# Moving one recurrence ahead of the one-hot rows, and its buffers into the up projection's tiles

## The chip, the cores and the metric

The program runs on one core of one Trainium2 chip. The metric is the device time of one execution in microseconds (us); the median of three timed runs of the kernel before is 1087.49 us (1087.26 to 1087.87). One further execution was recorded by the hardware profiler. Five engines appear in it: PE (TensorE, matrix products; its weight loads are listed as PEld), DVE (VectorE), ACT (ScalarE), POOL (GpSimd) and SP (SyncE, which issues transfers). They run side by side and wait for each other only through semaphores.

## The reference, cut to what matters

The model has two layers over 2 x 1024 tokens of width 128. The first layer adds a bidirectional Mamba block and a memory with learned keys (top 8 of 1024 cells for each of 8 heads). The second layer normalises the result and adds two things: a linear recurrence over time, and a mixture of experts (4 usable experts, the best 2 of each token, 704 hidden columns each). The change touches the recurrence of the second layer:

```
xh = sqrt(1 - a_expit**2) * (x @ W_x + b_x)
gate_x = sigmoid(xh @ W_gx + b_gx)
gate_a = sigmoid(xh @ W_ga + b_ga)
a = gate_a * a_expit
h = a * h + sqrt(1 - a**2) * (gate_x * xh)     # one step in time, for each of 128 channels
out = (dx + h @ W_o + b_o) / 2
```

The experts compute `silu(x @ w1) * (x @ w3) @ w2`, weighted with the two best gates.

## The kernel before, in words

The first half of the span, up to about 523 us, is the Mamba block. The rest, `memory_and_second_layer`, handles the memory of layer one and all of layer two in four steps (`STEPS`) of 512 tokens, each written as one `chunk(j, n, n2)` per engine. Step j finishes the memory for its tokens and then does layer two for them; between these it prepares the memory of step n = j + 1 (one-hot matrices that scatter the chosen weights) and the key search of step n2 = j + 2. In step 2 there is no n2, in step 3 neither n nor n2. The order of every engine is written out by hand, so an instruction that waits holds up all that stands behind it on its engine.

What one step does, as far as the change touches it:

- PE scatters the memory's weights (L1459), mixes the values (`mixed`, L1468), multiplies for the next memory's gates (`dense`, L1435), and projects the normalised tokens to the recurrence's input and its two gates (L1515 to L1521).
- PE then computes the expert gate's logits (L1525) and the tokens' part of the recurrence's output (L1530, L1531), and transposes the next memory's weights (`turn`, L1442).
- The up projection follows, `hidden`, L1477: 22 tiles in two halves of 11 (`TILES`), each half followed by `outputs` (L1494, L1496). Tile i can start when ACT has read tile i - 2.
- ACT evicts each up tile: Silu into `hid` (L983) and a copy (L984). Tile i waits until GpSimd has finished tile i - 2. GpSimd multiplies the two (L914, `hidden`). Then, after its 22 products, GpSimd makes its half of the next step's weighted one-hot columns (`weighted`, L933); DVE makes the other half (L1222, L1230).
- ACT computes the two gates with Sigmoid (L1009). Between the halves of the up projection it does the Exp of the expert gate (L1015) and the root of the recurrence: a Square of the gate (L1017) and a Sqrt (L1019). When it changes from one function to another it may need a table load, which the profile shows as an instruction of its own.
- DVE makes the one-hot columns (two pieces, L1202 with output `cw`), multiplies gate and input (`gated`, L1267), makes the one-hot rows (`rows`: 16 pieces, L1202 with output `rone`) and its half of the weighted columns. Then come the recurrence (`recur`, L1271 to L1282, ending in a scan along time into `hT`) and the expert gate's selection (`gate`, L1287 to L1319). `add_up` (L1326) adds the experts' outputs, `find` (L1075, L1082) searches the keys of step n2 in scores that PE leaves in PSUM (`similar`, L1428). The first `find` can run early; the second needs scores that PE makes after the last up tile.

The recurrence's four buffers share memory with others: `xh` and `root` are one buffer with `ev` (evicted scatter sums), `gx` and `ga` lie in `sm` (their totals).

Of the kernel before, what the change touches and what calls it, by code (L numbers as in the profile page):

```python
# [11 lines left out]
ALU = mybir.AluOpType  # L12
ACT = mybir.ActivationFunctionType
# [730 lines left out]
TILES = 2 * FULL + 1  # L744
HT = XP * TILES
EARLY = 3
RPIECE = 16
WPIECE = 64
MARKS = 2 * TG + 2
# [4 lines left out]
def memory_and_second_layer(nc, io, t, m):  # L754
# [5 lines left out]
    with ExitStack() as ctx:  # L760
# [3 lines left out]
        def sem(name):  # L764
            return ctx.enter_context(nc.semaphore(name))
# [43 lines left out]
        a_col = sb("a_col", [P, 1])  # L809
# [22 lines left out]
        hid = sb("hid", [P, TILES, CH])  # L832
        ev = sb("ev", [RR, 2, 2, CC, SLOTS])
        sm = sb("sm", [RR, NSM, 2, CC, SLOTS])
        x2 = hid[:, 0].rearrange("p (n d) -> p n d", d=D)
        xh = root = ev[:].rearrange("r a b c s -> r (a b c s)")
        gx, ga = (sm[:, 2 * k:2 * k + 2].rearrange("r a b c s -> r (a b c s)") for k in range(2))

        sim = [ctx.enter_context(nc.psum_tensor(f"sim{i}", [P, CH], F32)) for i in range(2)]
        trps = ctx.enter_context(nc.psum_tensor("trps", [P, 2, PAIRS, P], F32))  # L840
# [20 lines left out]
        a_ok, asq_ok, coef_ok = sem("a_ok"), sem("asq_ok"), sem("coef_ok")  # L861
        link_ok, var_ok, sd_ok, x2_ok, x2_mm, x2T_ok = (sem(n) for n in ("l1_link", "l1_var", "l1_sd", "x2_ok", "x2_mm", "x2T_ok"))
        lg_mm, lg_ok, exp_ok = sem("lg_mm"), sem("lg_ok"), sem("exp_ok")
        gx_ok = sem("gx_ok")
        xh_mm, xh_ok, gate_mm, gate_ok, sq_ok, root_ok, h_ok = (
            sem(n) for n in ("xh_mm", "xh_ok", "gate_mm", "gate_ok", "sq_ok", "root_ok", "h_ok"))
        h1_mm, silu_ok, hid_ok, y_mm, acc_ok, at_mm, fin_ok = (
# [5 lines left out]
        with nc.Block() as block:  # L873
# [69 lines left out]
            @block.scalar  # L943
            def _(act):
                def normed(n):

                    xv = t["xnT"][:, bass.ds(CH * n, CH)].rearrange("d (g p) -> d g p", p=P)
                    nc.scalar.activation(xb[:], xv, ACT.Identity, bias=bsc[:, 1:2], scale=bsc[:, 0:1]).then_inc(xb_ok, 1)

                def dense(n, first, last):  # L950

                    for c in range(first, last):
                        act.wait_ge(g_mm, CC * n + c + 1)
                        nc.scalar.activation(gg[:, c].rearrange("r g p -> r (g p)"), gbank[c % 3], ACT.Gelu).then_inc(g_ok, 1)

                def evictions(j):

                    for k in range(SB):
                        act.wait_ge(s_mm, SB * j + k + 1)
                        if k >= 2:  # L960
                            act.wait_ge(sum_ok, SB * j + k - 1)
                        nc.scalar.activation(ev[:, k % 2], sps[k % 2][:, 0], ACT.Copy).then_inc(ev_ok, 1)  # L962

                def exponentials(n):
                    act.wait_ge(sc_ok, n + 1)
                    nc.scalar.activation(wsm[:], wsm[:], ACT.Exp).then_inc(ex_ok, 1)

                def weights(n):

                    act.wait_ge(tr_ok, n + 1)  # L970
                    wT = trps[:, 1].rearrange("p a t -> p (a t)")
                    act.wait_ge(ei_ok, n + 1)
                    nc.scalar.activation(wr, wT, ACT.Copy, scale=WSCALE).then_inc(hi_ok, 1)
                    act.wait_ge(hi_ok, 2 * n + 1)
                    nc.scalar.activation(wp[:, 0], wr[:, :, None].to_broadcast([P, PAIRS * P, 2]), ACT.Copy).then_inc(hi_ok, 1)

                def hidden(j, first, last):

                    for i in range(first, last):
                        act.wait_ge(h1_mm, HT * j + i + 1)  # L980
                        if i >= 2:
                            act.wait_ge(hid_ok, HT * j + i - 1)
                        nc.scalar.activation(hid[:, i % TILES], hbank[i % 2][0], ACT.Silu)  # L983
                        nc.scalar.activation(h3[:, i % 2], hbank[i % 2][1], ACT.Copy).then_inc(silu_ok, 1)  # L984

                def chunk(j, n, n2):

                    if n2 is not None:
                        act.wait_ge(sim_ok, TG * n2)
                        normed(n2)  # L990
                    evictions(j)
                    if n is not None:
                        exponentials(n)
                    act.wait_ge(var_ok, j + 1)
                    nc.scalar.activation(rstd[:], rstd[:], ACT.Sqrt).then_inc(sd_ok, 1)
                    if n is not None:
                        act.wait_ge(o_mm, j + 1)
                        dense(n, 0, GA)
                    act.wait_ge(x2_mm, j + 1)
                    nc.scalar.activation(x2T[:], sim[0][:], ACT.Copy).then_inc(x2T_ok, 1)  # L1000
                    if n is not None:
                        dense(n, GA, GB)
                    act.wait_ge(xh_mm, j + 1)
                    nc.scalar.activation(xh, hps[0][:], ACT.Copy, scale=coef[:, 0:1]).then_inc(xh_ok, 1)
                    if n is not None:
                        dense(n, GB, CC)
                    for k, (gate, bank) in enumerate(((gx, hps[1][:]), (ga, yps[:].rearrange("p n d -> p (n d)")))):
                        act.wait_ge(gate_mm, 2 * j + k + 1)
                        nc.scalar.activation(gate, bank, ACT.Sigmoid, bias=bg[:, k:k + 1]).then_inc(gate_ok, 1)  # L1009
                    hidden(j, 0, EARLY)  # L1010
                    if n is not None:
                        weights(n)
                    hidden(j, EARLY, TILES)
                    act.wait_ge(lg_ok, j + 1)
                    nc.scalar.activation(w8[:, :, 0:XE], w8[:, :, 0:XE], ACT.Exp).then_inc(exp_ok, 1)  # L1015
                    act.wait_ge(gx_ok, j + 1)
                    nc.scalar.activation(root, ga, ACT.Square, scale=a_col[:, 0:1]).then_inc(sq_ok, 1)  # L1017
                    act.wait_ge(sq_ok, j + 1)
                    nc.scalar.activation(root, root, ACT.Sqrt, scale=-1.0, bias=1.0).then_inc(root_ok, 1)  # L1019
                    hidden(j, TILES, HT)  # L1020
                    act.wait_ge(hid_ok, HT * (j + 1))

                act.wait_ge(bn_ok, 1)
                nc.scalar.activation(bsc[:, 0:1], bsc[:, 0:1], ACT.Sqrt).then_inc(bsd_ok, 1)
                act.wait_ge(weff_mm, 1)
                nc.scalar.activation(weff[:], sim[0][:], ACT.Copy).then_inc(weff_ok, 1)
                act.wait_ge(bsc_ok, 1)
                normed(0)
                act.wait_ge(w_in, W_ALL)
                nc.scalar.activation(a_col[:], a_col[:], ACT.Sigmoid).then_inc(a_ok, 1)  # L1030
                dense(0, 0, CC)
                act.wait_ge(asq_ok, 1)
                nc.scalar.activation(coef[:], coef[:], ACT.Sqrt).then_inc(coef_ok, 1)
                act.wait_ge(coef_ok, 1)
                exponentials(0)
                weights(0)
                act.wait_ge(sim_ok, TG)
                normed(1)
                for j in range(STEPS):
                    chunk(j, j + 1 if j + 1 < STEPS else None, j + 2 if j + 2 < STEPS else None)  # L1040

            @block.vector
            def _(dve):
# [217 lines left out]
                    after()  # L1261
                    nc.vector.tensor_tensor(w8[:, :, 0:XE], lg, z_col[:, :, None].to_broadcast([P, TG, XE]), ALU.subtract).then_inc(lg_ok, 1)

                def gated(j):

                    dve.wait_ge(gate_ok, 2 * j + 2)
                    nc.vector.tensor_tensor(gx, gx, xh, ALU.mult).then_inc(gx_ok, 1)  # L1267

                def recur(j, link, after):

                    nc.vector.tensor_tensor(carry[:], hT[:, CH - 1:CH], follows[:, bass.ds(j, 1)], ALU.mult)  # L1271
                    dve.wait_ge(gx_ok, j + 1)
                    dve.wait_ge(sq_ok, j + 1)
                    link(nc.vector.tensor_scalar(ga, ga, a_col[:, 0:1], None, ALU.mult))
                    after()
                    dve.wait_ge(root_ok, j + 1)
                    link(nc.vector.tensor_tensor(root, root, gx, ALU.mult))
                    after()
                    link(nc.vector.scalar_tensor_tensor(out=root[:, 0:1], in0=ga[:, 0:1], scalar=carry[:], in1=root[:, 0:1],
                                                        op0=ALU.mult, op1=ALU.add))  # L1280
                    after()
                    nc.vector.tensor_tensor_scan(hT[:], ga, root, 0.0, ALU.mult, ALU.add).then_inc(h_ok, 1)  # L1282
# [54 lines left out]
                def chunk(j, n, n2):  # L1337

                    made, made2 = [NUMBER_LINKS], [0]
                    link, after = links(j, link_ok, [LINKS], made2)  # L1340
# [9 lines left out]
                    if n is not None:  # L1350
                        indices(n, made)
                        columns(n, made)
                    gated(j)
                    if n is not None:
                        rows(0, PAIRS * P)
                        weighted(n, made)
                    recur(j, link, after)
                    gate(j, link, after)
                    add_up(j, 0)
                    add_up(j, 1)  # L1360
# [326 lines left out]
```

## Time and profile before

| | |
|---|---|
| median of the timed runs | 1087.49 us (1087.26 to 1087.87) |
| profiled execution: its time | 1088.3 us |
| profiled execution: its span | 1086.5 us |
| busy share of the span: PE, DVE, ACT, POOL | 79%, 76%, 58%, 49% |
| mean granted clock of TensorE | 0.898 of full speed |
| steps 0 to 3 of the second half | about 628, 744, 862 and 970 us to the end |

The span runs from the first to the last recorded instruction; the execution's time is 1.8 us longer. An engine's busy share is a mean over stages with different limits. In the second half the stages alternate: for some of them DVE works without a gap, for others PE does. A row of the timeline gives start and duration of one instruction or a merged run of them, with the idle time ahead of it and what ended that in brackets. An instruction's duration there includes time in which it has been dispatched but waits for a resource.

### The profile page before, as it was taken

Reading aid. Unit: us, or ns where it says so; the run is one execution under the profiler, and the core shown is the slowest. Engines: PE = TensorE matmul, PEld = TensorE weight load, DVE = VectorE, ACT = ScalarE, POOL = GpSimd, SP = SyncE. Lnnn points to the kernel's source line nnn. Section 1 sums busy time; section 2 is a strip of 40 time slices with the busy share of each in tenths; the row PEclk is TensorE's granted clock in tenths of the full one; section 3 lists DMA queues with packets and bytes.
Section 4 is the critical chain, followed back from the end, with each engine's and each line's share of the span. In section 5 each row is a group of like instructions: output and inputs, shape, how many; then the busy total and the mean of one; then the engine's idle time right before and its main releaser. Section 6 shows DMA issues by size and latency. Waiting matters only on the chain.

```text
span 1086.5 us, 14053 instructions
## 1 busy us (share of the span) xinstructions
PE 855.2 (79%) x4736; PEld 500.2 (46%) x4736; DVE 824.1 (76%) x2200; ACT 625.6 (58%) x1118; POOL 533.9 (49%) x314
## 2 busy tenths in 40 slices
PE   2777738889888889877432179997999889997998
PEld 2223324444444444437310064656645654675565
DVE  5566548999999999974489969998798979932021
ACT  4366779999999999945120026442464146522452
POOL 0022207999998998970000242584084526561332
PEclk9888858999999999999565579999899999997799
DMA  3124224244153251200700000000000000000000
GB/s 86 41 95 142 80 81 113 59 113 121 49 126 97 59 136 39 60 0 21 290 1 0 1 2 1 1 1 23 1 0 1 22 2 0 1 22 2 0 1 11
DMA packets 22002, 51.55 MB, mean 47 GB/s; under 512 B 3903, under 2 KB 10978, under 8 KB 21546
## 3 DMA queue, kind: packets, MB, share of 16 engines
q1 hardware_dynamic: 21929, 50.66, 15.8%
q8 instruction: 37, 0.61, 0.2%
q14 instruction: 36, 0.29, 0.1%
HBM read 39.90 MB, written 10.75 MB: 47 GB/s over the span
## 4 chain that ended last, share of the span: by engine, by line
PE 27%; DVE 19%; ACT 2%; POOL 2%; issue 1%; DMA 0%; SPq 0%; DVEq 0%; ACTq 0%
PE hps L1477 5%; DVE rone L1202 4%; PE sps L1477 4%; DVE i L1082 4%; PE yps L1468 3%; PE sim L1496 2%; PE yps L1496 2%; DVE s L1075 2%; POOL hid L914 2%; PE sps L1435 2%; PE sps L1459 1%; DVE sm L1143 1%; ACT ev L962 1%; PE yps L1494 1%; PE sim L1494 1%
## 5 line engine op out<-in xcount | busy, mean ns | idle before, releaser
L625 POOL TENSOR_TENSOR hc<-hst,cb 128x1024 f32<-128x1024 f32 x128 | 300.0, 2372 | 50.9 <-DVE hst L587 49.8
L587 DVE TENSOR_TENSOR_SCAN hst<-dA,dbx 128x1024 f32<-128x1024 f32 x128 | 286.0, 2271 | 8.0 <-ACT dA L569 5.3
L914 POOL TENSOR_TENSOR hid<-hid,h 128x512 f32<-128x512 f32 x88 | 139.9, 1601 | 198.1 <-ACT h L984 197.9
L558 ACT ACTIVATE prod<-uT,BT 128x256 f32<-128x256 f32 x442 | 188.4, 494 | 3.3 <-PE dbx L507 2.9
L507 PEld LDWEIGHTS dbx<-ident,prod 128*128 128x128 f32 x1024 | 112.6, 143 | 147.8 <-DVE hst L587 90.6
L507 PE MATMUL dbx<-ident,prod 128*128 128x128 f32 x1024 | 142.3, 283 | 41.1 <-DVE hst L587 27.0
L569 ACT ACTIVATE dA<-dtr,Au 128x1024 f32<-128x1024 f32 x128 | 145.4, 1137 | 1.2 <-DVE hst L587 1.0
L531 PE MATMUL yps<-hc,red 128*64 128x512 f32 x512 | 139.1, 623 | 3.4 <-POOL hc L625 3.4
L1202 DVE TENSOR_TENSOR rone<-ecell,iota_r 128x2048 f16<-128x2048 f16 x64 | 104.0, 1698 | 0.0
L1477 PE MATMUL hps<-x2T,w 128*128 128x512 f32 x176 | 87.0, 618 | 1.0 <-ACT h L984 0.9
L1477 PE MATMUL sps<-x2T,w 128*128 128x512 f32 x176 | 84.3, 601 | 0.7 <-ACT h L984 0.7
L933 POOL TENSOR_TENSOR cw<-cw,wp 128x1024 f16<-128x1024 f16 x16 | 30.3, 1921 | 86.1 <-DVE cw L1230 86.1
L190 POOL TENSOR_TENSOR u_t<-dt_t,xc 128x1024 f32<-128x1024 f32 x6 | 16.7, 2799 | 112.4 <-DVE dt_t L347 112.4
L962 ACT ACTIVATE ev<-sps 128x256 f32<-128x256 f32 x64 | 24.5, 383 | 81.6 <-PE sps L1459 79.8
L922 POOL TENSOR_TENSOR gg<-sm,gg 128x256 f32<-128x256 f32 x64 | 45.6, 729 | 48.5 <-DVE sm L1143 48.4
L1459 PE MATMUL sps<-cw,rone 128*128 128x32 f16 x1024 | 41.4, 200 | 27.9 <-DVE sm L1143 27.8
L983 ACT ACTIVATE hid<-sps 128x512 f32<-128x512 f32 x44 | 26.3, 597 | 62.1 <-PE sps L1477 53.0
L1477 PEld LDWEIGHTS hps<-x2T,w 128*128 128x128 f32 x176 | 33.6, 196 | 44.7 <-issue 31.3
L1477 PEld LDWEIGHTS sps<-x2T,w 128*128 128x128 f32 x176 | 33.5, 194 | 44.0 <-issue 30.7
L983 ACT ACTIVATE hid<-hps 128x512 f32<-128x512 f32 x44 | 26.3, 598 | 46.4 <-PE hps L1477 36.3
L1459 PEld LDWEIGHTS sps<-cw,rone 128*128 128x128 f16 x1024 | 36.3, 103 | 34.3 <-DVE sm L1143 31.9
L1496 PE MATMUL yps<-w,hid 128*128 128x128 f32 x320 | 44.2, 285 | 0.0
(241 smaller groups left out, 1418.4 us busy)
## 6 DMA issues: line engine op xcount, KB each, us to landing
cb<-scr_c SPq DMA_DIRECT2D x64, 256.0 KB, 4.0
dtr<-scr_dt SPq DMA_DIRECT2D x32, 256.0 KB, 5.5
scr_xc<-xc SPq DMA_DIRECT2D x8, 512.0 KB, 3.6
scr_dt<-dt_t SPq DMA_DIRECT2D x8, 512.0 KB, 4.6
xch<-scr_xc SPq DMA_DIRECT2D x8, 512.0 KB, 4.6
w<-w_dram SPq DMA_DIRECT2D x1, 2816.0 KB
w<-w_dram SPq DMA_DIRECT2D x1, 1408.0 KB
scr_x<-x SPq DMA_DIRECT2D x2, 512.0 KB, 3.2
```

The source lines that it names most:

```text
L507: last = nc.tensor.transpose(dbx[k % 2][:, n * P:(n + 1) * P], prod[:, g % NP, n, q].rearrange("t i e -> t (i e)"), t["ident"][:])
L531: last = nc.tensor.matmul(yps[q // 2][E64 * j:E64 * j + E64, cols], m["red"][:], hc[:, (k + j) % NHC, cols], start=False, stop=(p == NPAIR ...
L558: ins = nc.scalar.activation(out, u_, ACT.Copy, scale=b_)
L569: nc.scalar.activation(dA[:, k % NA], m["dtr"][:, q], ACT.Exp, scale=m["Au"][:, u, QE * p + q:QE * p + q + 1]).then_inc(dA_ok, 1)
L587: nc.vector.tensor_tensor_scan(hst[:, k % NH], dA[:, k % NA], dbx[k % 2][:], 0.0, ALU.mult, ALU.add).then_inc(scan_ok, 1)
L625: nc.gpsimd.tensor_tensor(hc[:, k % NHC], hst[:, k % NH], cb[:, g % NC_], ALU.mult).then_inc(hc_ok, 1)
L914: nc.gpsimd.tensor_tensor(h, h, h3[:, i % 2], ALU.mult).then_inc(hid_ok, 1)
L983: nc.scalar.activation(hid[:, i % TILES], hbank[i % 2][0], ACT.Silu)
L1202: return nc.vector.tensor_tensor(out, idx[:, t0:t1, None, :].to_broadcast([P, t1 - t0, half, 2]), iota_r[:, 0:cols].rearrange("p (c x) -> ...
L1459: last = nc.tensor.matmul(sps[k % 2][:, :, :, :, s].rearrange("r w b c -> r (w b c)"), rone[:, tok], cw[:, tok].rearrange("p w c -> p (w c ...
L1477: ins = nc.tensor.matmul(hbank[i % 2][w], w13[:, w, p, k * P:(k + 1) * P], x2T[:], start=True, stop=True)
L1496: last = nc.tensor.matmul(ybank[q][:, g], hid[:, k, blk], w2[:, p, k], start=False, stop=(k == tile0 + FULL - 1))
```

## The change

The four buffers move into tiles 7 to 10 of `hid` (`LRU_TILE` = 11 - 4 = 7). These tiles are free from the end of one step's second half until the eighth up tile of the next, so ACT now waits ahead of tile 7 of the first half until the step's scan is done (`h_ok`). ACT does Square and Sqrt directly after the two Sigmoids, ahead of the first up tile. DVE does the product of gate and input and the whole recurrence directly after the one-hot columns, ahead of the rows. The semaphore `gx_ok` is gone. GpSimd's part of the code does not change.

```
+LRU_TILE = TILES - 4
-        xh = root = ev[:].rearrange("r a b c s -> r (a b c s)")
-        gx, ga = (sm[:, 2 * k:2 * k + 2].rearrange("r a b c s -> r (a b c s)") for k in range(2))
+        xh, gx, ga, root = (hid[:, LRU_TILE + k] for k in range(4))
...
                     for i in range(first, last):
                         act.wait_ge(h1_mm, HT * j + i + 1)
+                        if i == LRU_TILE:
+                            act.wait_ge(h_ok, j + 1)
...
+                    act.wait_ge(gate_ok, 2 * j + 2)
+                    nc.scalar.activation(root, ga, ACT.Square, scale=a_col[:, 0:1]).then_inc(sq_ok, 1)
+                    act.wait_ge(sq_ok, j + 1)
+                    nc.scalar.activation(root, root, ACT.Sqrt, scale=-1.0, bias=1.0).then_inc(root_ok, 1)
                     hidden(j, 0, EARLY)
                     if n is not None:
                         weights(n)
                     hidden(j, EARLY, TILES)
                     act.wait_ge(lg_ok, j + 1)
                     nc.scalar.activation(w8[:, :, 0:XE], w8[:, :, 0:XE], ACT.Exp).then_inc(exp_ok, 1)
-                    act.wait_ge(gx_ok, j + 1)
-                    nc.scalar.activation(root, ga, ACT.Square, scale=a_col[:, 0:1]).then_inc(sq_ok, 1)
-                    act.wait_ge(sq_ok, j + 1)
-                    nc.scalar.activation(root, root, ACT.Sqrt, scale=-1.0, bias=1.0).then_inc(root_ok, 1)
                     hidden(j, TILES, HT)
...
-                def gated(j):
-
+                def recur(j, link, after):
+
+                    nc.vector.tensor_tensor(carry[:], hT[:, CH - 1:CH], follows[:, bass.ds(j, 1)], ALU.mult)
                     dve.wait_ge(gate_ok, 2 * j + 2)
-                    nc.vector.tensor_tensor(gx, gx, xh, ALU.mult).then_inc(gx_ok, 1)
-
-                def recur(j, link, after):
-
-                    nc.vector.tensor_tensor(carry[:], hT[:, CH - 1:CH], follows[:, bass.ds(j, 1)], ALU.mult)
-                    dve.wait_ge(gx_ok, j + 1)
+                    nc.vector.tensor_tensor(gx, gx, xh, ALU.mult)
                     dve.wait_ge(sq_ok, j + 1)
                     link(nc.vector.tensor_scalar(ga, ga, a_col[:, 0:1], None, ALU.mult))
...
-                    gated(j)
+                    recur(j, link, after)
                     if n is not None:
                         rows(0, PAIRS * P)
                         weighted(n, made)
-                    recur(j, link, after)
                     gate(j, link, after)
```

## Rows read from the trace of the kernel before

**Rows 1.** The page: the chain that ended last, shares by engine.
```profile
PE 27%; DVE 19%; ACT 2%; POOL 2%; issue 1%; DMA 0%; SPq 0%; DVEq 0%; ACTq 0%
```

**Rows 2.** The chain in order of time: start us, us, what.
```profile
586.48 18.16 DVE rone L1202 x16
...
675.96 27.81 DVE rone L1202 x16
...
725.33 1.58 DVE s L1075 x16
...
767.66 0.88 DVE stats L1240 x4
...
794.11 10.78 POOL hid L914 x5
...
808.51 1.31 PE yps L1496 x10
...
842.70 1.58 DVE s L1075 x16
...
884.93 0.88 DVE stats L1240 x4
...
922.38 1.31 PE yps L1496 x10
```

**Rows 3.** Timeline of ACT in step 0: start, us, line, output<-input, [idle before <-releaser].
```profile
666.89 0.68 ACT L1009 ACTIVATE sm<-yps,bg 128x512 f32<-128x512 f32 x1
...
670.72 0.60 ACT L983 ACTIVATE hid<-hps 128x512 f32<-128x512 f32 x1 [1.85 <-PE hps L1477]
...
683.80 0.60 ACT L983 ACTIVATE hid<-sps 128x512 f32<-128x512 f32 x1 [1.12 <-POOL hid L914]
...
692.95 0.71 ACT L1017 ACTIVATE ev<-sm,a_col 128x512 f32<-128x512 f32 x1
693.67 1.28 ACT L1019 ACT_TABLE_LOAD   x1
694.96 0.63 ACT L1019 ACTIVATE ev<-ev 128x512 f32<-128x512 f32 x1
```

**Rows 4.** The same of steps 1 and 3: ACT's first up tile.
```profile
789.11 0.60 ACT L983 ACTIVATE hid<-hps 128x512 f32<-128x512 f32 x1 [4.69 <-PE hps L1477]
...
1017.09 0.60 ACT L983 ACTIVATE hid<-hps 128x512 f32<-128x512 f32 x1 [8.92 <-PE hps L1477]
```

**Rows 5.** Timeline of DVE in step 0.
```profile
674.20 1.76 DVE L1267 TENSOR_TENSOR sm<-sm,ev 128x512 f32<-128x512 f32 x1
...
704.41 3.57 DVE L1230 TENSOR_TENSOR cw<-cw,wp 128x1024 f16<-128x1024 f16 x4
707.90 1.22 DVE L1271 TENSOR_TENSOR carry<-hT,follows 128x1 f32<-128x1 f32 x1
...
712.62 0.16 DVE L1287 TENSOR_REDUCE z_col<-w 128x4 f32<-128x32 f32 x1
```

**Rows 6.** L1202 and L914 in 674 to 700 us: count, ns min/median/max, first and last start.
```profile
L1202 DVE TENSOR_TENSOR rone<-ecell,iota_r x13: 1209/2282/2286, 675.9 to 699.2; 128x2048 f16<-128x2048 f16 x13
...
L914 POOL TENSOR_TENSOR hid<-hid,h x10: 1726/2244/2247, 673.6 to 692.5; 128x512 f32<-128x512 f32 x10
```

**Rows 7.** Timeline of DVE in step 3, where GpSimd is idle.
```profile
1007.98 0.68 DVE L1267 TENSOR_TENSOR sm<-sm,ev 128x512 f32<-128x512 f32 x1
1008.58 0.15 DVE L1271 TENSOR_TENSOR carry<-hT,follows 128x1 f32<-128x1 f32 x1
...
1041.26 1.22 DVE L1282 TENSOR_TENSOR_SCAN hT<-sm,ev 128x512 f32<-128x512 f32 x1
```

**Rows 8.** Timeline of PE in step 0: the scores of the second and third search.
```profile
722.53 1.88 PE L1428 MATMUL hps<-weff,xb 128*128 128x512 f32 x4
```

**Rows 9.** Stretches of steps 1 and 3: busy us of PE, PEld, DVE, ACT, POOL, clock, DMA.
```profile
783.00:789.00 6.00, 6.00 (x14) 3.39 (x14) 3.19 (x7) 1.41 (x2) 0.00 (x0) 0.50 0.00 0
...
1007.00:1017.00 10.00, 10.00 (x25) 6.14 (x25) 1.01 (x4) 1.17 (x1) 0.00 (x0) 0.50 0.00 0
```

More of the change, by code:

```diff
@@ L863, in memory_and_second_layer @@
         lg_mm, lg_ok, exp_ok = sem("lg_mm"), sem("lg_ok"), sem("exp_ok")
-        gx_ok = sem("gx_ok")
         xh_mm, xh_ok, gate_mm, gate_ok, sq_ok, root_ok, h_ok = (
@@ L1262, in logits @@
                     nc.vector.tensor_tensor(w8[:, :, 0:XE], lg, z_col[:, :, None].to_broadcast([P, TG, XE]), ALU.subtract).then_inc(lg_ok, 1)
-                def gated(j):
-                    dve.wait_ge(gate_ok, 2 * j + 2)
-                    nc.vector.tensor_tensor(gx, gx, xh, ALU.mult).then_inc(gx_ok, 1)
                 def recur(j, link, after):
                     nc.vector.tensor_tensor(carry[:], hT[:, CH - 1:CH], follows[:, bass.ds(j, 1)], ALU.mult)
-                    dve.wait_ge(gx_ok, j + 1)
+                    dve.wait_ge(gate_ok, 2 * j + 2)
+                    nc.vector.tensor_tensor(gx, gx, xh, ALU.mult)
                     dve.wait_ge(sq_ok, j + 1)
```

## The prediction

> **What bounds the kernel now.** I read the chain of waits first, by engine and then in order of time, and after it the timelines of the four steps engine by engine. By engine the chain lies mostly on PE and DVE, with little on GpSimd and ACT [rows 1]; in order of time one sees that the limit changes from step to step. In step 0 DVE works without a gap from the one-hot columns to the end of the key search, and the rows alone hold 27.81 us [rows 2]. In step 1 DVE ends its work of that stage early: the second search begins at 842.70, when PE's scores come, so PE bounds the step, and in the first half of its up projection PE waits for GpSimd through ACT (five products in 10.78 us) [rows 2]. Step 2 has no key search and is PE's in the same way; step 3 has only PE's path.
>
> The second thing to see is that DVE's rows and GpSimd's products take turns. The same 16 rows take 18.16 us in the prelude, where GpSimd is idle, and 27.81 us in step 0 [rows 2], where most single ones show 2.28 us [rows 6]. From 675.96 on, nine products still follow, the last from 692.5 to 694.7 [rows 6], so one product costs DVE (27.81 - 18.16) / 9 = 1.07 us. A row alone is 18.16 / 16 = 1.13, a turn of both 2.2. Small two-input instructions pay as well: the carry, one element per partition, takes 1.22 us beside GpSimd and 0.15 without [rows 5, 7].
>
> **ACT's part.** Square 0.71, a table load 1.28 and Sqrt 0.63 [rows 3] now stand between the Sigmoid and the load for Silu: 2.62 us. In step 0 the first Silu had waited 1.85 for PE [rows 3], so it comes 0.8 later (671.5); of this 0.4 is left at the third tile, because the second tile is ready and follows at once. Step 2 has the same pattern. In steps 1 and 3 that idle time is 4.69 and 8.92 [rows 4], and the cost is nothing. The load ahead of Exp and that ahead of Silu remain, so the number of loads per step is the same. Whether Square runs without a load right behind a Sigmoid is not in the trace: it costs between 0 and 1.28 us more; I take 0, since Square starts behind Exp without one [rows 3].
>
> The row of the load is weighed against a rule: in the Trainium skill, ScalarE: Activation LUTs, What ACT_TABLE_LOAD costs, a switch costs about 2.66 us, the load of 1.28 plus a drain. In the trace Square ends at 693.66, the load starts at 693.67 and Sqrt at 694.96 [rows 3], so nothing stands beside the 1.28. By the page the first Silu of steps 0 and 2 would be another 1.4 us late.
>
> **The new wait** for the scan ahead of tile 7: behind it stand ACT's later evictions, hence PE's up tiles and GpSimd's products. ACT reached that tile at 683.80 in step 0 [rows 3]; by the walk below the scan is done near 680, so the wait costs nothing while DVE is less than 3.7 us later than I think.
>
> **DVE in step 0**, the main term. The second column piece ended at 674.2, where the gate's product starts [rows 5]; it had let GpSimd's first product pass, and this now comes 0.8 later, so the piece ends at 673.1. The root is ready by 670.3. The moved work by itself is 0.15 + 0.68 + 0.5 (the scaling of the gate, estimated as a little under the product) + 0.68 + 0.15 + 1.22 = 3.4 us [rows 7], and products 0 to 3 of GpSimd fall among it, with 1.07 each. Walking turn by turn I get the end of the scan and of product 3 together at about 680.1; which of them goes first I can't say. Seven products are left for the rows: they end at 680.1 + 18.16 + 7 x 1.07 = 705.8, against 703.8 before [rows 2].
>
> There the second half's products begin. The weighted columns alone are 3.1 us (3.57 less one product, and 0.6 for the subtraction [rows 5]); two to three products fall among them: 5.3 to 6.4 us, the end at 711.1 to 712.2. The expert gate started at 712.62 [rows 5], now that much earlier: by 0.4 to 1.5. What remains of the gain is that the recurrence's small instructions no longer stand in the second half's products; the first half's eleven products are paid by DVE in either order. What follows on DVE moves with it up to the second search, which began at 725.3 [rows 2]. PE's scores for it start at 722.53 and are the first half of that row, 0.9 us [rows 8], so with PE's own shift (next paragraph) it starts at 723.5 at the earliest, or 724.3. Step 0 gains 0.4 to 1.1; I take 0.8, nearest to the walk's middle.
>
> **GpSimd and PE in steps 1 and 2.** In step 1 the first product starts late because of PE, and the moved work lies among products 0 to 2: -0.1. In step 2 PE waits for the seventh product. It ended four turns before the last, 694.7 - 8.8 = 685.9 in step 0's times; now it ends at 685.7 or 686.7, as product 3 goes before or behind the scan: -0.2 or +0.8, and I take +0.2, since the two ask within a few hundredths of each other. Step 3 has no rows, and its root is off the path: 0.
>
> **The sum**: -0.8 - 0.1 + 0.2 = -0.7 at the start of step 3. There PE runs at half its clock (0.50) until about 1018 [rows 9]; work that begins earlier within that stretch gains between half and all of its lead, so -0.35 to -0.7; I take -0.5. The profiled execution of 1088.3 us (span 1086.5 and 1.8 around it) becomes 1087.8; the median of the timed runs lies 0.8 below the profiled one, which gives 1087.0. Bounds of the unknowns: every place in which the order of turns is open is worth one turn, 1.07, and there are two on the path; with the Square's load the forecast's own range is 1085.3 to 1089.7, that is 0.2% to either side, which is also what a measurement can tell from no change.
>
> **Rivals.**
> (a) The clock spares step 1. There PE fell to half its clock (1.2 of 2.4 GHz) between 783 and about 790 [rows 9], after the dense products, in a stage of short matmuls; steps 0 and 2 do the same work at full clock. The price: from the normalisation to the first output, 767.66 to 808.51 = 40.85 us in step 1, 884.93 to 922.38 = 37.45 in step 2 [rows 2], 3.4 less. A shift of under a microsecond might be enough to spare it: 1087.0 - 3.4 = 1083.6. Against it: the work ahead of the fall stays as it is. 0.18.
> (b) Slower: the clock falls in step 2 as it did in step 1, in the same stage, which stays marginal. It decides if step 2's short matmuls, now some 0.9 us earlier, meet what step 1's met. Price 3.4: 1087.0 + 3.4 = 1090.4, of which step 3's slow stretch may take a part back. 0.14.
> (c) DVE gains more: in step 0 the whole distance to PE's scores and, GpSimd being freer beside the recurrence, one turn in each of steps 1 and 2: -1.9 - 1.1 - 1.1 = -4.1, some 1083.5 to 1085. For it: a small instruction blocks GpSimd for less than a row does. Against it: products follow each other no faster than PE's tiles come. 0.07.
> (d) The scan isn't early, or ACT waits for it: if DVE reached the scan after ACT's tile 7, each of steps 0 to 2 would lose what it is late by; 2 us each would be 1087.5 + 6 - 1 = 1092. Against it: 3.7 us of slack. 0.06.
> Forecast: 0.55.
>
> So faster 0.25 (a, c), within 0.2% 0.55, slower 0.20 (b, d). The range from 1083.5 to 1090.4 takes in a, b and nearly all of c; d is left out.
>
> **What would show it.** Right: the first Silu of step 0 at about 671.5 with no idle time ahead of it; the scan near 680 in step 0, its end ahead of ACT's tile 7, with no wait of ACT for DVE; rows that start about 5 us later and take about 25.6 us; the expert gate about a microsecond earlier; the second search of step 0 no more than 1.8 earlier. Wrong: an idle ACT ahead of tile 7, two table loads between Sigmoid and Sqrt, or a first half of the up projection in step 2 that is over 1 us longer. The clock in the stage before the up projection of each step tells (a) and (b).

## The result, and the profile after

The changed kernel takes 1079.58 us (1078.33 to 1080.02, four runs) against 1087.38 us (1087.18 to 1087.87, four runs) in the same comparison: a ratio of 0.9937, with a 95% interval from 0.9914 to 0.9960. A later and larger one gave 1079.52 us (1078.46 to 1081.05, seven runs) against 1083.99 us (1082.63 to 1091.85, 26 runs), 0.9954 (0.9936 to 0.9972). Executions of the kernel before thus spread over 9 us, and its first runs, within 0.7 us of each other, had not shown that; the changed kernel's eleven lie within 3 us. The median of the kernel before was 1083.99 to 1087.59 us in the five comparisons of this document, that of the changed order 1079.52 to 1079.96 in three (e9 below among them), so the gain is 4.5 to 7.8 us; ratios are taken within one comparison. The forecast of 1087.0 us was too high, and its range, which ended at 1083.5, too.

The profiled execution took 1079.93 us with a span of 1078.1, 8.4 less than before; the execution before, of 1088.3, is one of the longer ones of its kernel, so the account of the 8.4 that follows is one of this pair. First the page of the changed kernel, the chain that ended last by engine:

```profile
DVE 23%; PE 23%; ACT 3%; POOL 1%; issue 1%; DMA 0%; SPq 0%; DVEq 0%; ACTq 0%
```

DVE and PE now carry equal shares, where PE had 27% and DVE 19% [rows 1]. The chain in order of time says where that comes from (changed kernel; start us, us, what):

```profile
641.29 9.05 PE yps L1464 x64
651.09 0.88 DVE stats L1241 x4
679.42 25.60 DVE rone L1203 x16
...
723.15 1.58 DVE s L1076 x16
...
733.25 1.58 DVE s L1076 x16
755.90 7.43 PE yps L1464 x64
764.07 0.88 DVE stats L1241 x4
...
792.40 25.60 DVE rone L1203 x16
...
846.22 1.58 DVE s L1076 x16
...
868.72 7.42 PE yps L1464 x64
876.89 0.88 DVE stats L1241 x4
...
904.12 6.59 POOL hid L913 x3
...
975.29 9.05 PE yps L1464 x64
985.09 0.89 DVE stats L1241 x4
```

The same chain of the kernel before, rows that were not shown ahead (the last two searches, and the mixings of the values):

```profile
642.30 9.05 PE yps L1468 x64
...
735.43 1.58 DVE s L1075 x16
...
757.86 9.05 PE yps L1468 x64
...
852.80 1.58 DVE s L1075 x16
...
875.22 8.97 PE yps L1468 x64
```

Three things are to be seen. First, the one-hot rows (`rone`) are on the chain in step 1 as well: DVE bounds that step now, where before it was PE through GpSimd [rows 2]. Second, from a step's normalisation to its fourth search it takes 733.25 - 651.09 = 82.16 and 846.22 - 764.07 = 82.15 us; before it was 735.43 - 652.10 = 83.33 and 852.80 - 767.66 = 85.14. Third, the mixings that start at 755.90 and 868.72 take 7.43 and 7.42 us, where the same 64 products took 9.05 and 8.97. The first and the last mixing take 9.05 in both executions.

From normalisation to normalisation the three steps took 115.56, 117.27 and 108.21 us before (the normalisations stand in [rows 2], that of step 3 at 993.14) and take 112.98, 112.82 and 108.20 now. So -2.58, -4.45 and 0. The other -1.4 of the 8.4 lie ahead of the first changed instruction (the first normalisation comes 1.01 earlier) and in step 3 (0.35). The first of these isn't the change's: the mixing ahead of it starts 1.01 earlier too.

What the clock did, in stretches of both kernels: us, busy us of PE, PEld, DVE, ACT, POOL, then the clock and the DMA share. The kernel before, the mixing ahead of step 1 and the stage ahead of its up projection:

```profile
759.00:762.00 3.00, 3.00 (x17) 3.00 (x16) 2.97 (x38) 0.00 (x0) 0.00 (x0) 0.50 0.00 0
782.00:789.00 7.00, 7.00 (x19) 4.06 (x19) 3.82 (x10) 2.41 (x3) 0.00 (x0) 0.57 0.00 0
```

And the changed kernel, in the same mixing and in the stage ahead of step 1's up projection:

```profile
756.00:763.00 7.00, 7.00 (x63) 7.00 (x64) 4.81 (x55) 1.70 (x2) 0.00 (x0) 1.00 0.00 0
...
782.00:789.00 7.00, 6.69 (x16) 2.76 (x15) 6.93 (x8) 5.84 (x11) 4.30 (x3) 1.00 0.00 0
```

The granted clock was 0.50 (1.2 of 2.4 GHz) inside the old mixing, 1.00 inside the new one. Such a stretch at half the clock is called a fall from here on. In the stage ahead of step 1's up projection, where [rows 9] show 0.50, it is 1.00 now; step 1 starts 3.6 us earlier, and from 778.4 to 785.4, which is the old stretch moved by that, it is 1.00 too. So the two mixings gain 9.05 - 7.43 = 1.62 and 8.97 - 7.42 = 1.55, and step 1's stage is spared. Right ahead of the mixing of step 1 PE waited for GpSimd in both executions, 1.82 us before and 1.74 now, so that wait does not tell them apart.

The parts that the prediction walked through, in step 0 of the changed kernel, ACT first (timeline; columns as in [rows 3]):

```profile
666.59 0.72 ACT L1012 ACTIVATE hid<-hid,a_col 128x512 f32<-128x512 f32 x1
667.33 1.28 ACT L1014 ACT_TABLE_LOAD   x1
668.62 0.63 ACT L1014 ACTIVATE hid<-hid 128x512 f32<-128x512 f32 x1
669.27 1.28 ACT L984 ACT_TABLE_LOAD   x1
670.56 0.60 ACT L984 ACTIVATE hid<-hps 128x512 f32<-128x512 f32 x1
...
682.81 0.60 ACT L984 ACTIVATE hid<-sps 128x512 f32<-128x512 f32 x1 [1.13 <-POOL hid L913]
```

and DVE:

```profile
672.12 1.23 DVE L1267 TENSOR_TENSOR carry<-hT,follows 128x1 f32<-128x1 f32 x1
...
673.87 1.49 DVE L1271 TENSOR_SCALAR hid<-hid,a_col 128x512 f32<-128x512 f32 x1
...
678.20 1.22 DVE L1279 TENSOR_TENSOR_SCAN hT<-hid 128x512 f32<-128x512 f32 x1
679.34 25.68 DVE L1203 TENSOR_TENSOR rone<-ecell,iota_r 128x2048 f16<-128x2048 f16 x16
...
705.66 5.59 DVE L1231 TENSOR_TENSOR cw<-cw,wp 128x1024 f16<-128x1024 f16 x4
711.18 0.17 DVE L1284 TENSOR_REDUCE z_col<-w 128x4 f32<-128x32 f32 x1
...
714.17 0.17 DVE L1305 TENSOR_TENSOR top<-top,z_col 128x8 f32<-128x8 f32 x1
714.37 1.30 DVE L1308 TENSOR_TENSOR pick<-topf,iota_e 128x16 f32<-128x16 f32 x2
...
716.00 0.17 DVE L1316 TENSOR_TENSOR xw<-pick 128x16 f32<-128x16 f32 x1
```

Against the normalisation's start the scan ends 28.3 us in, the rows take 25.6 us, and the expert gate starts 60.09 in, against 60.52 before [rows 2, 5]. Between there and the second search another 0.74 us are won (73.23 - 72.06 is 1.17 in all): of the gate's small two-input instructions one now waits for a GpSimd product (1.30), where before two did, as these rows of the kernel before show (the first is its scaling of the gate, for the last section):

```profile
709.04 0.47 DVE L1274 TENSOR_SCALAR sm<-sm,a_col 128x512 f32<-128x512 f32 x1
...
715.54 1.07 DVE L1308 TENSOR_TENSOR top<-top,z_col 128x8 f32<-128x8 f32 x1
716.64 0.26 DVE L1311 TENSOR_TENSOR pick<-topf,iota_e 128x16 f32<-128x16 f32 x2
...
717.23 1.13 DVE L1319 TENSOR_TENSOR xw<-pick 128x16 f32<-128x16 f32 x1
```

### The profile page after: what moved, and what is told of

Its sections match the earlier page's. It is cut to its first block, busy times and chain, and to the rows that moved or that the text cites. A ratio compares the mean times of both kernels' runs of the same rounds, so it can differ in the third digit from the quotient of the medians.

```text
span 1078.1 us, 14049 instructions
## 1 busy us (share of the span) xinstructions
PE 849.2 (79%) x4736; PEld 496.7 (46%) x4736; DVE 824.1 (76%) x2200; ACT 625.9 (58%) x1118; POOL 534.3 (50%) x314
## 4 chain that ended last, share of the span: by engine, by line
DVE 23%; PE 23%; ACT 3%; POOL 1%; issue 1%; DMA 0%; SPq 0%; DVEq 0%; ACTq 0%
DVE rone L1203 6%; DVE i L1083 4%; PE hps L1473 3%; PE yps L1464 3%; PE sps L1473 3%; DVE s L1076 2%; PE sim L1492 2%; PE yps L1492 2%; PE sps L1431 2%; PE sps L1455 2%; DVE sm L1144 1%; DVE cw L1231 1%; DVE xc L1323 1%; ACT ev L961 1%; PE sim L1554 1%
## 5 line engine op out<-in xcount | busy, mean ns | idle before, releaser
L1203 DVE TENSOR_TENSOR rone<-ecell,iota_r 128x2048 f16<-128x2048 f16 x64 | 95.3, 1561 | 0.0
L1492 PE MATMUL sim<-w,hid 128*128 128x128 f32 x320 | 44.2, 285 | 0.0
```

What stands on the lines that cost most here:

```text
L1203: return nc.vector.tensor_tensor(out, idx[:, t0:t1, None, :].to_broadcast([P, t1 - t0, half, 2]), iota_r[:, 0:cols].rearrange("p (c x) -> ...
L1492: last = nc.tensor.matmul(ybank[q][:, g], hid[:, k, blk], w2[:, p, k], start=False, stop=(k == tile0 + FULL - 1))
```

## The experiments

The theory after the result: the order of the work is worth about 1.2 us in each of steps 0 and 1, and the rest is TensorE's clock, which falls less often. Rivals: the order alone does it, or the new place of the buffers, or the clock spares steps at certain moments only, so that a delay would bring the falls back.

**A delay once, ahead of step 0.** Idle DVE instructions (three took 1.57 us, six 3.19) in the prelude shift all that follows and leave the steps as they are. The edit, in both kernels:

```
+                for q in range(3):          # 6 in the longer one
+                    nc.vector.memset(hid[:, 1 + q], 0.0)
```

> The kernel before with three memsets of 128x512 on DVE in the prelude, ahead of the key search for step 1: a pure delay of an estimated 1 to 2 us for the whole second half, nothing else. Clock theory (the gain is mostly that TensorE's clock falls to half in fewer places, because the stages begin at other moments): the time moves by something else than the delay, by -1.5 to -6 or by over +3, and the falls in the mixing of steps 1 and 2 or ahead of step 1's up projection come or go. Work theory (the order of the work itself removes waits): 1087.5 plus the delay, 1088.5 to 1089.5, with the same falls in the same stages.

> The kernel before with six such memsets, a delay of an estimated 2 to 4 us. Clock theory: a time off the line of the delay, and other stages at half clock than without delay or with three. Work theory: 1089.5 to 1091.5, the same falls.

> The changed kernel with three memsets in the same place. Clock theory: off the line of the delay, up to +6 as falls come back (1081 to 1086), or less than the delay. Work theory: 1079.6 plus the delay, 1080.6 to 1081.6, no fall ahead of an up projection in steps 0 to 2.

> The changed kernel with six memsets. Clock theory: off the line, the falls in other stages than with three. Work theory: 1081.6 to 1083.6, the falls as in the changed kernel.

> The changed kernel once more, with more rounds, since executions of the kernel before spread from 1082.6 to 1091.8 in the last comparison. Order theory (the order alone is worth about 2.2 us: 1.0 to 1.2 in each of steps 0 and 1, nothing in step 2; all else is where TensorE's clock happens to fall): over many executions the gain is 3 to 7 us, and a step from mixing to mixing takes 112.8 us where no clock falls in the mixing and 114.5 where it does. Clock theory (nothing but the clock): over many executions the medians meet within 1 us.

Measured: the kernel before with three 1085.92 us (1082.08 to 1088.58; ratio 1.0003, 0.9975 to 1.0030), with six 1090.53 (1.0051, 1.0030 to 1.0072); the changed kernel with three 1081.17 (0.9972, 0.9958 to 0.9986), with six 1083.32 (0.9983, 0.9964 to 1.0002), without 1079.52. In the changed kernel the medians rise by 1.65 and 3.80 us for delays of 1.57 and 3.19, the median without delay being one of another comparison. In the profiles the mixings ahead of steps 1 and 2 fell to half the clock in all six cases of the kernel before (two mixings in each of three executions, alone and with either delay; one of them took 8.97, the others 9.05) and in none of the eight of the changed one (its two profiles without delay and two with). A fall ahead of an up projection of steps 0 to 2 comes in one step of each of the three executions of the kernel before, not always step 1 (step 2 with either delay), and in none of the changed one's. So the moment counted from the start of the program does not decide it, over the delays tried. In step 1 of e1, where that stage kept its full clock, the old order needs 849.74 - 766.41 = 83.33 us to the fourth search, what step 0 needs. That isolates the order of the work: 83.33 - 82.15 = 1.18 us in step 1 as in step 0, and step 1's other 1.81 (85.14 - 83.33) were the fall ahead of its up projection.

**TensorE kept busy ahead of the mixings.** Two idle products of 128x512 on PE right before each mixing, in both kernels:

```
+                    for _ in range(2):
+                        nc.tensor.matmul(hps[0][:], t["ident"][:], t["xnT"][:, 0:CH], start=True, stop=True)
```

> The kernel before with two idle 128x512 matrix products (1.72 us at full clock) on PE where it waits 1.8 us for GpSimd ahead of the mixing, in all four steps. If the clock is what the mixing loses, every mixing takes 7.4 us instead of 9.05 and the time falls by about 1.6 us per fall that is spared, 3 to 5 us in all (1080 to 1083 where the kernel before has 1085). If the mixing is slow for another reason, its length stays and the time rises by 0 to 1 us.

> The same in the changed kernel. Order theory: it has at most one or two falls left in the mixings, so it gains 1 to 3 us (1077 to 1079), and stays 2 to 6 us below the kernel before with the same addition. Clock theory: both kernels with the addition take the same time within 1 us.

Measured: the kernel before becomes 1079.48 us (1075.20 to 1081.41; 0.9932, 0.9903 to 0.9960) without any of the change, the changed kernel 1076.15 (1072.83 to 1084.84; 0.9935, 0.9909 to 0.9961). No mixing falls in these two profiles. In the second, four of ten executions took 1082 to 1085; its profiled one is such a one, and there the clock fell ahead of the up projections of all three steps instead. In e6's the clock fell ahead of the up projections of steps 0 and 2. So idle work of 1.96 us per step, put where PE had waited 1.82 (in step 1), gives the old kernel as much as the change did (0.9932 against 0.9937 and 0.9954), and where a mixing is spared a fall can come elsewhere.

**One part alone.** In e8 the old order of DVE with ACT's early root (Square and Sqrt behind the Sigmoids; the root in a buffer of its own, the others as before). In e9 the whole new order with the old buffers and no wait ahead of tile 7:

```
-        xh, gx, ga, root = (hid[:, LRU_TILE + k] for k in range(4))
+        xh = ev[:].rearrange("r a b c s -> r (a b c s)")
+        root = s8w[:].rearrange("p a r k -> p (a r k)")
+        gx, ga = (sm[:, 2 * k:2 * k + 2].rearrange("r a b c s -> r (a b c s)") for k in range(2))
...
-                        if i == LRU_TILE:
-                            act.wait_ge(h_ok, j + 1)
```

> ACT's part alone: Square and Sqrt ahead of the up projection as in the changed kernel, into a buffer that the key search leaves idle (the search's scores, made one allocation for it), while DVE keeps its order (gated product, rows, weighted columns, recurrence). Order theory with DVE as the cause: from the normalisation to the second key search of step 0 it takes 73.2 us as in the kernel before, and the first Silu comes 0.85 later. Rival, that the table loads taken out from between the halves are the gain: 72.1 us as in the changed kernel.

> The changed order on ACT and DVE with the recurrence's input and gates in the old buffers (ev, sm), its root in the key search's idle score buffer, and no wait ahead of tile 7. If neither the place of the buffers nor the new wait matters: in each of steps 0 and 1 the second search starts 71.98 us and the fourth 82.1 us after the normalisation, the median lies within 1 us of the changed kernel's 1079.5. If the wait or the place costs something, the first outputs come earlier than 36.96 us after the normalisation.

Measured: e8 1084.29 us (1082.67 to 1087.81; 1.0005, 0.9990 to 1.0020), no gain. Its steps 0 and 1 reach the fourth search in 82.86 us, 0.47 less than the 83.33 of the old order without a fall, and PE's first output comes 38.09 us behind the normalisation in all three steps, where it was 36.97 in steps 0 and 2 of the kernel before. The cause is in its chain, from which this row is taken:

```profile
787.38 14.32 POOL hid L916 x7
```

The later Silu hands GpSimd its products later, and beside the rows seven of them in a row bound PE's first half: two more than [rows 2] show. With DVE's recurrence ahead of the rows this is gone: 36.95 to 36.96 in the changed kernel. So ACT's half alone brings nothing; DVE's half alone was not run, since it needs the early root. In this profile the mixing ahead of step 1 took 9.05 and the one ahead of step 2 7.43, without DVE's new order. e9 took 1079.96 us (1078.17 to 1080.89; 0.9934, 0.9913 to 0.9956), its steps within 0.05 us of the changed kernel's: the buffers' new place and the wait neither cost nor bring anything.

**The short products moved.** The tokens' part of the recurrence's output (eight short products on PE) goes from ahead of the up projection to between its tiles, in the changed kernel (e10), there with idle products ahead of the mixings and of step 3's transposes (e11), and in the kernel before (e12):

```
-                    for g in range(TG):
-                        blk, out = slice(g * P, (g + 1) * P), sim[0][:, g * D:(g + 1) * D]
-                        ...
-                    hidden(j, 0, EARLY)
-                    hidden(j, EARLY, TILES)
+                    hidden(j, 0, EARLY + 1)
+                    for g in range(TG):
+                        ...
+                        hidden(j, EARLY + 1 + g, EARLY + 2 + g)
+                    hidden(j, EARLY + 1 + TG, TILES)
```

> The changed kernel, with the eight short matmuls per step that put the tokens' part into the recurrence's output (wdx, 3.3 us in one stretch ahead of the up projection) spread among the fourth to eighth up tile, where PE waits for GpSimd. Clock theory for the fall ahead of an up projection: this stretch is where it starts, so no fall stands there in any of steps 0 to 2. Order theory of the steps: PE and with it DVE's columns begin about 1.4 us earlier, so steps 0 and 1 gain 1 to 1.5 us each, 1076 to 1078. Rival, that the products among the tiles hold GpSimd's pace up: step 2 is longer by 1 to 3 us and the sum is 1079 to 1082.

> The same and two idle products ahead of each mixing, three more in step 3 ahead of the transposes, where PE waits for the normalisation. Clock theory: mixings of 7.4 us, step 3's stretch at full clock up to the gates; 1069 to 1074. If the clock falls anyway in step 3: 1074 to 1077.

> The kernel before with the short matmuls spread in the same way. Clock theory: no fall ahead of an up projection, executions of 1088 and more disappear, the median falls by 2 to 4 us to 1080 to 1082. Order theory: it stays 2 to 4 us above the changed kernel with the same edit, as steps 0 and 1 keep 1.2 us each.

Measured: e10 1084.09 us (0.9976, 0.9963 to 0.9990), 4.1 more than e9, the same order of DVE and ACT in the same comparison; e11 1078.51 (0.9923, 0.9903 to 0.9943); e12 1084.58 (0.9983, 0.9965 to 1.0000), 0.5 above e10. All three missed what was expected of them. In e10 the expert gate starts 4.0 us earlier, yet the fourth search comes 2.2 later (84.37), since PE's first output is 2.6 later (39.58): what is saved ahead of the up projection is lost inside it. Why it costs that much there was not followed further.

**The length of a step.** This decides between the order and the moment. Two idle DVE instructions in each of steps 0 and 1, ahead of the key search, make the steps of the changed kernel as long as the old ones were, and those of the kernel before longer still:

```
+                        nc.vector.memset(cand[:], 0.0)
+                        nc.vector.memset(ecells[:], 0.0)
```

> The changed kernel, with two idle VectorE instructions (clearing two tiles again, some 1.3 us by estimate) in steps 0 and 1, right before each key search's last part. If the order of the work alone keeps TensorE's clock up: no fall in the mixings of steps 1 and 2, each of the two steps longer by the delay and nothing else, 1079.5 + 2 x 1.3 = 1082. If the moment at which a mixing comes decides: the falls come back in at least one of these mixings, 1.6 us each, 1083.5 to 1086.

> The kernel before with the same two idle VectorE instructions in steps 0 and 1. If the moment decides, its mixings of steps 1 and 2 may now come at full clock, which gives back what the delay costs: 1083 to 1085. If the order decides: the falls stay, and the delay is added where VectorE bounds the step, 1084 + 2.6 = 1086.6.

Measured: f1 1085.80 us (1081.63 to 1088.04, twelve runs) and f2 1085.90 us (1083.24 to 1087.89, twelve runs) against 1086.04 us (1082.41 to 1090.01, 23 runs) of the kernel before: 0.9995 (0.9978 to 1.0011) and 0.9995 (0.9979 to 1.0010). In the changed order a delay of 1.3 us in two steps, 2.6 in all, takes away the whole gain. Its chain shows what came with it:

```profile
649.70 0.88 DVE stats L1241 x4
...
733.17 1.58 DVE s L1076 x16
755.60 9.05 PE yps L1466 x64
765.40 0.88 DVE stats L1241 x4
...
848.85 1.58 DVE s L1076 x16
871.99 9.05 PE yps L1466 x64
```

The fourth search comes 733.17 - 649.70 = 83.47 us behind the normalisation, near the 83.33 of the kernel before, and both mixings are back at 9.05. Steps 0 and 1 are 115.70 and 116.39 us long, 2.72 and 3.57 more than in the changed kernel, 6.3 together: 2.6 for the delay, 3.2 for the two mixings and 0.4 between search and mixing. This execution took only 1082.51 us all the same, 2.6 more than the changed kernel's, since it won 1.4 ahead of step 0, 1.6 in a last mixing at full clock (7.42) and 0.7 in step 3. Most of f1's twelve executions took longer than that, up to 1088.04; they left no profile, so which stretches they lose is not shown.

In f2 the old order is longer by the delay as well, yet only one of its two mixings fell, and none of the stages ahead of the up projections of steps 0 to 2:

```profile
652.13 0.88 DVE stats L1240 x4
...
736.73 1.58 DVE s L1075 x16
759.87 7.42 PE yps L1470 x64
...
875.45 8.79 PE yps L1470 x64
```

The fourth search comes at 736.73 - 652.13 = 84.60, 1.27 later than 83.33, and by the medians the delay costs nothing that can be told from the spread. Between f1 and f2 the order of the work is still worth 84.60 - 83.47 = 1.13 us per step, and their medians are the same. So the order by itself does not keep the clock up: how the work of a step is spaced in time decides. In the changed order 1.3 us per step bring both falls back; that the same delay spares a mixing in the old order rests on the one profiled execution of f2. It isn't a limit on the distance between mixings either: 117.5 us lie between the first two of f2, more than the 115.7 of f1, and the second of f2 ran at full clock.

**Idle products in step 3 too.** The changed kernel with e7's two products ahead of each mixing and three more ahead of step 3's transposes:

```
+                        if n is None:
+                            for _ in range(3):
+                                nc.tensor.matmul(hps[0][:], t["ident"][:], t["xnT"][:, 0:CH], start=True, stop=True)
```

> The changed kernel with two idle 128x512 products ahead of each mixing, and three more in step 3 ahead of the transposes. If the clock of mixings and of step 3 is what can still be won: 1071 to 1075, below the 1076.2 of the changed kernel with idle products ahead of the mixings alone. If the products only move the fall to the stage ahead of an up projection: 1076 to 1082, as in four of ten executions of that kernel.

Measured: 1075.70 us (1072.15 to 1078.89, six runs; 0.9906, 0.9883 to 0.9930), the lowest median here, with an interval that overlaps e7's. In its profile step 3 starts at full clock (1.00 from 986.95 to 994, where the changed kernel has 0.50 from 986.6 to 1010.5) and falls later (0.56 from 1000 to 1007, the first up tile included); its first output comes 37.04 us behind the normalisation, 41.79 in the changed kernel. The falls ahead of the up projections of steps 0 to 2 stay, as in e7.

## Why the prediction was wrong

The step that failed is the sum's handling of TensorE's clock: it had no line for the mixings at all, and held the fall in step 1 fixed while it sized step 1's term.

Right by the rows: the first Silu of step 0 comes 0.85 later, with no idle time ahead of it (forecast 0.8). Square runs behind Sigmoid without a load of its own. By the Trainium skill (ScalarE: Activation LUTs, What ACT_TABLE_LOAD costs) the early root would by estimate have cost 1.4 us more; the rows of the changed kernel decide for the 1.28 alone, since Sqrt starts at 668.62, where the load of 667.33 ends. The scan ends 28.3 us behind the normalisation (forecast 28.0), tile 7 waits for GpSimd alone, the rows take 25.60 (25.6), the gate starts 0.43 earlier (0.4 to 1.5), and step 2 is unchanged (+0.2). Rival (d) is out by the same rows.

Missed, in order of size:

- **The clock.** The prediction held one fall to be in play, that of step 1's stage [rows 9], as rival (a) with 3.4 us and 0.18. That fall did go, and on a chain that DVE bounds it is worth 1.81, since PE's 3.4 are then no longer on the path whole. But the mixings were not looked at. Two of them ran at half the clock and now don't, 1.62 and 1.55, 3.2 together: the largest term, and one for which the sum has no line. Rows 2 had the steps' starts and the outputs, none of the mixings; one table of the granted clock over the whole second half would have shown five more stretches at 0.50 from 640 us on, four of them in the mixings.
- **Step 1's term, -0.1.** It was sized in a step that a fall had slowed. There PE bounded, so DVE's gain seemed to be worth nothing. Without the fall DVE bounds step 1 as it does step 0, and the order is worth 1.18 there. The term depended on the rival, and the sum treated the two as separate.
- **Step 0's term, -0.8.** It is -1.17. The turns that were walked, to the gate's start, gave 0.43; 0.74 more came in the gate, where one turn less is lost (0.17 twice and 1.30, where it was 1.07, 0.26 and 1.13). The upper end of 1.1 left that out, though the case (c) named its kind.

The stated range has a slip of its own: 1085.3 to 1089.7 is 0.2% around the 1087.49 of the kernel before, while the terms named beside it, two turns of 1.07 to either side of 1087.0 and the Square's load, give 1084.9 to 1090.4.

By the terms: 1.17 + 1.18 of order, 1.62 + 1.55 of mixings and 1.81 of step 1's stage are 7.3 of the 8.4 us between the two profiled executions, and 1.0 lies ahead of the change (the 0.35 of step 3 is lost again between search and mixing in steps 0 and 1: 2.58 and 4.45 are 0.2 and 0.1 less than their terms). Up to 3.5 us of the distance from 1087.0 to 1079.58 may be chance: the forecast counts from 1087.49, and medians of the kernel before in later comparisons went down to 1083.99. Shown by f1: the change has the mixings' part only by the length that it gave the steps. For the 1.81 of step 1's stage no run shows that: neither f1's profile nor those of e1 and f2, with the old length or a longer one, have a fall there. What stays open is by which rule the clock falls: no experiment here predicts which mixing or stage it will be.

**What to carry to other kernels.** List the granted clock over all stages before sizing a change, and price a shift of the critical path by what it can do to each stretch at half clock, in both directions; then size every term twice, with the fall and without it, since the fall changes which engine bounds. A gain of a few us in a kernel whose executions spread by 9 is to be checked with a delay of the same size put back: here a delay of 2.6 us took away all of it.

**Not expected of the hardware.** The scaling of the gate, a one-input instruction, took 1.49 us beside GpSimd and 0.47 in the kernel before (at 709.04, where GpSimd was idle until 710.16): it is held up beside GpSimd, as two-input ones are, though it waits for no semaphore of GpSimd there. By the Trainium skill, SBUF — State Buffer, Who interferes with whom, a tensor_scalar that enters a mode with two ports can contend for the pair that DVE shares with GpSimd; the two rows fit that, but the mode is not in the trace. And 1.3 us of idle DVE time in each of two steps cost nothing that shows in the times of the kernel before, and 2.7 and 3.6 us in those two steps of the changed one.
